# One expert chosen inside attention and the shared expert, and value blocks moved into waits of TensorE

## The chip, the core and the metric

The kernel is one program on one core of a Trainium2 chip. The core has a matrix engine (TensorE, PE in the profile; its weight loads are PEld), a vector engine (VectorE, DVE), a scalar engine (ScalarE, ACT), GpSimd (POOL) and SyncE (SP), which here issues most DMAs. Each runs its own list of instructions in order; they meet only at semaphores. The metric is the device time of one execution in microseconds, lower is better.

## The reference

x has 8 batches of 256 rows of 256 numbers (fp32); the context has 8 x 77 rows. Eight blocks follow each other, each adding to x a function of its layer norm:

```python
x = x + L0_xattn(norm(x), ctx, bias, mask)      # a0: 16 heads of 16, scores + bias
x = x + L0_ffn(norm(x))                         # f: gates, squared relu, row before
x = x + L1_xattn(norm(x), ctx)                  # f: gelu(x @ ctx.T) @ ctx
x = x + L1_ffn(norm(x))                         # e1: softmax over 8 experts, the top 2 (width 352)
x = x + L2_xattn(norm(x), ctx, mask)            # a2: 16 heads, causal, keys = values = ctx, @ W + b
x = x + L2_ffn(norm(x))                         # s2 and e2, below
x = x + L3_xattn(norm(x), ctx)                  # a3: 16 heads with Wq, Wk, Wv, Wo
x = x + L3_ffn(norm(x))                         # q3: int8 product
# L2_ffn, per row:
shared = swiglu(x, sg, su, sd)                  # width 512, all rows
logits = x @ gate_w.T                           # 8 experts
score  = sigmoid(max(logits))
routed = swiglu(x * score, rg[top], ru[top], rd[top])   # one expert of 8
out    = shared + routed
```

## The kernel before

The program is a row of stages: setup, a0, f, e1, a2, r2, s2, e2, a3, q3. Behind each stands `end_stage` (line 332 and around it), a barrier of four engines on `stage_done`: each drains, counts one up and waits for all four. SP waits for the same counter before it issues the loads of a stage.

**Attention** (a0, a2, a3) is a software pipeline of slots, written out by hand and the same loop on each engine (`for s in slots_of(stage)`). There are NU = 32 units, four to a batch; unit s (8 heads of 128 rows) has its scores in slot s, transposes in s + 2, values in s + 3. Functions of b give the slots of what is done once a batch: out-projection 4b + 7, addition of its sum to x (`add_sum`, line 952) and statistics 4b + 8, normalisation 4b + 9, transposes of the normalised rows 4b + 10 (the input of the next stage, in XT). a2 and a3 also gather the rows of the expert stage before them (`add_gathered`, slot 4b - 6, lines 999 and 1002), normalise (4b - 5) and transpose them (4b - 4), so their slots begin at -11. PSUM has 8 banks: scores use 0 to 3, transposed probabilities 4 and 5, outputs of the heads 6; bank 7 (BANK_X) is shared by queries, out-projection and transposes of rows, and `bank_x_free` waits until each of the last users has been copied out. Within a slot TensorE's order is scores, values, queries, out-projection, row transposes, unit transposes; VectorE's is addition of the sum, sums of the exponentials, biased scores and their maximum (lines 1021, 1025), scaled outputs (1044), statistics, gathered rows.

**Value blocks.** The values are spread to block matrices VP and VL before an attention: for each i in 0 to 3 TensorE multiplies by `firstrows` and `leftrows` into two banks (line 1454, eight records), VectorE copies them with masks (lines 982, 984). `blocks_psum` and `blocks_ready` count, four to a layer. For a2 all four stand at the end of f on TensorE, and on VectorE behind f's barrier; for a3 they stand in slot 0, before the queries of batch 0.

**Stage f** is another slot pipeline of 8 + 4 slots; in the last four the batches drain. In slot s TensorE does the second norm's transposes and the logits of batch s - 3 and the ranks of s - 4, VectorE `two_slots(s - 4)`, `add_mlp(s - 2)`, `two_experts(s - 3)`; `expert_tables` follows the loop.

**Expert stages** (e1, s2, e2) run `tile_pipeline`: tile i is loaded (or copied from XT in s2) in body i, multiplied by the two up weights in body i + 1 (line 1718), transposed in i + 2 (1726), multiplied by the down weight in i + 3 (1738). s2 is the shared expert over 16 tiles; in it VectorE also scales the rows of x (`rows_out_of_x`, 1321) and GpSimd scatters them for e2.

**r2, the routing stage** between a2 and s2: TensorE makes the transposed logits (line 1672) two batches at a time, ScalarE copies them, TensorE transposes them (1679), VectorE copies all, finds the best expert (`first_of`), ScalarE takes a sigmoid of the maximum; TensorE counts with a triangle and ones (1686, 1687), and VectorE makes the tables of tiles and slots. Meanwhile SP, behind a2's barrier, loads the shared expert's three weights (512 KB each) and the last routed expert's.

Of the kernel before, what the change touches and what calls it, by code (L numbers as in the profile page):

```python
# [11 lines left out]
ALU = mybir.AluOpType  # L12
# [3 lines left out]
P = 128  # L16
# [53 lines left out]
def build(nc, a):  # L70
    with ExitStack() as ctx:
# [58 lines left out]
        def carve(sizes, at=0):  # L130
# [37 lines left out]
        YG = {stage: [f.rearrange("p (t k d) -> p t k d", t=T, d=D) for f in pair] for stage, pair in YG.items()}  # L168
        shared_w = [W[:, 2 * k:2 * k + 2].rearrange("p a g d -> p (a g d)") for k in range(2)]
# [9 lines left out]
        LTs = tmp[0:E, 0:4 * S].rearrange("e (u n) -> e u n", u=2)  # L179
# [18 lines left out]
        FREE_BANKS = ((0, 1), (2, 3), (6, 7), (4, 5))  # L198
# [28 lines left out]
        lt_psum = sem("lt_psum"); lt_ready = sem("lt_ready"); lg_psum = sem("lg_psum")  # L227
# [18 lines left out]
            ("setup", "a0", "f", "e1", "a2", "r2", "s2", "e2", "a3", "q3"))}  # L246
# [42 lines left out]

        def batch_at(slot_of, s):  # L290

            b, j = divmod(s - slot_of(0), UNITS)
            return b if j == 0 and 0 <= b < B else None

        def slots_of(stage):

            return range(gather_slot(0, 0, 0, 1) if stage in FED_FROM else 0, transpose_slot(B - 1) + 1)
# [92 lines left out]
        def _(sp):  # L390
# [42 lines left out]
            square(3, "L2_WT")  # L433
            zero_rows(xs2, SLOTS["e2"])

            def expert_tiles(stage):
# [25 lines left out]
            expert_tiles("e1")  # L462
# [5 lines left out]
            for e in range(E - 1):  # L468
# [5 lines left out]
            for k, name in enumerate(("L2_sgT", "L2_suT")):  # L474
                sp.dma_start(shared_w[k].rearrange("p (g f) -> p g f", g=G),
                             a[name].rearrange("(g p) f -> p g f", p=P)).then_inc(shared_loaded, 16)
            sp.dma_start(shared_wd.rearrange("p (c d) -> p c d", c=4),
                         a["L2_sdT"].rearrange("(c p) d -> p c d", p=P)).then_inc(shared_loaded, 16)
            for k, name in enumerate(("L2_rgT", "L2_ruT")):
                sp.dma_start(l2_w(E - 1, k), a[name][E - 1].rearrange("(g p) f -> p g f", p=P)).then_inc(moe_loaded, 16)  # L480
            sp.dma_start(l2_wd(E - 1), a["L2_rdT"][E - 1].rearrange("(c p) d -> p c d", p=P)).then_inc(moe_loaded, 16)
# [19 lines left out]
        def _(pool):  # L501
# [189 lines left out]
            end_stage(pool, "r2")  # L691
# [13 lines left out]
        def _(act):  # L705
# [163 lines left out]
            def route(stage, first):  # L869
                for n in range(B // 2):  # L870
                    act.wait_ge(lt_psum, first + n + 1)
                    after(act, lg_psum, first + n - 1)
                    act.activation(LTs[:, n % 2], PS[0:E, 2 * (n % 2)], ACT.Copy).then_inc(lt_ready, 1)
                act.wait_ge(route_dve, 1)
                act.activation(score[:, :], top[:, 0], ACT.Sigmoid).then_inc(route_act, 1)
                end_stage(act, stage)

            def experts(stage):
# [4 lines left out]
                def body(i, live):  # L883
                    if live(0):
# [30 lines left out]
            route("r2", 0)  # L915
# [27 lines left out]
        def _(dve):  # L943
# [61 lines left out]
            def attention(stage):  # L1005
# [42 lines left out]
                for s in slots_of(stage):  # L1048
                    if s == 0 and stage == "a3":
                        for i in range(B // 2):  # L1050
                            value_blocks(2, i)
# [208 lines left out]
            expert_tables()  # L1260
            end_stage(dve, "f")

            def route():
                n_slots = SLOTS["e2"]
                every = slice(0, NT)
# [3 lines left out]
                dve.wait_ge(lg_psum, B // 2)  # L1269
                dve.tensor_copy(LG[:, :, :], PS[:, 1, 0:NT * E].rearrange("p (t e) -> p t e", t=NT))  # L1270
                dve.drain()
# [4 lines left out]


                dve.wait_ge(count_psum, 1)
                dve.tensor_copy(count[:, 0], PS[:, 3, 0:NT * E].rearrange("p (t e) -> p t e", e=E))
# [9 lines left out]
                dve.tensor_tensor(slot, slot, PS[:, 2, 0:NT * E].rearrange("p (t e) -> p t e", e=E), ALU.add)  # L1289
                dve.tensor_reduce(tiles_of[:, 0], whole[:, :, :], AX.X, ALU.add)  # L1290
                dve.drain()
                dve.tensor_copy(tiles_of[:, 1], tiles_of[:, 0])
                dve.drain()
                end = running_sums(tiles_of[:, 1], tiles_of[:, 2], E, lambda x, lo, hi: x[:, lo:hi])
                start = tiles_of[:, 3]
# [11 lines left out]
                dve.tensor_tensor(picked[:, 0], hot[:, 0], slot, ALU.mult)  # L1307
                dve.drain()
                dve.tensor_reduce(slot_f[:, 0], picked[:, 0], AX.X, ALU.add)
                dve.drain()  # L1310
                dve.tensor_copy(slot_u[:, 0:1], slot_f[:, 0:1])
                dve.wait_ge(route_act, 1)
                dve.tensor_tensor(RSTDS[:, :], RSTDS[:, :], score[:, :], ALU.mult)
                dve.drain()
                end_stage(dve, "r2")
# [495 lines left out]
```

## Time and profile before

| | us |
|---|---|
| timed runs, median of 3 (lowest, highest) | 1160.98 (1159.98, 1161.36) |
| the profiled execution: own time | 1159.67 |
| the profiled execution: span from first to last instruction | 1157.9 |
| TensorE busy in it | 918.1 (79%) |
| VectorE, ScalarE, GpSimd busy | 570.1, 450.0, 383.3 |
| mean granted TensorE clock | 0.882 of full speed |

The profile names an instruction group by its line in the kernel, engine, operation and operands, with a count, and in brackets the idle time of the engine before it and what ended that. DVEq or PEq L332 as a releaser is another engine's barrier. One matmul in fp32 shows as two records. The granted clock is 1.00 (2.4 GHz) or 0.50 (1.2 GHz) at any time; a stretch shows the mean. The terms of a change are differences within the span, so they apply to the execution's own time as they are.

### The profile page before, as it was taken

The page shows a single profiled execution, that of the slowest core. Times are in us where ns is not written, and L with a number is a line of the kernel's source. Part 1 is how long each engine was busy: PE and PEld are TensorE (multiplying, and loading weights), DVE is VectorE, ACT ScalarE, POOL GpSimd, SP SyncE. Part 2 cuts the span into 40 slices and gives each one's busy share as a digit, 9 for nine tenths or more (in the row PEclk, how much of TensorE's full clock was granted, in tenths as well). Part 3 has the DMA queues.
Part 4 walks back from the last instruction along what each step waited for, and adds up shares of the span by engine and source line. Part 5 has one row for each costly group of instructions (what it writes and reads, how often), then busy time and mean ns, then how long its engine had stood idle before and what let it go on. Part 6 is the DMA issues. An engine that isn't in the chain of part 4 may idle for free. (4 is left out here: it accounts for less than half of the span.)

```text
span 1157.9 us, 18872 instructions
## 1 busy us (share of the span) xinstructions
PE 918.1 (79%) x5686; PEld 617.3 (53%) x5687; DVE 570.1 (49%) x1290; ACT 450.0 (39%) x879; POOL 383.3 (33%) x725
## 2 busy tenths in 40 slices
PE   6688866886799999926777649997999977877763
PEld 4455544775666666714444415664666655545541
DVE  4778854674432212237998532221111125777774
ACT  4355534652132223205666422221222213555654
POOL 5656642455300000046875302110000022566550
PEclk9899987997599999966899869998999986797895
DMA  5599103011111111128310030001111110000002
GB/s 173 166 371 385 44 1 123 10 47 46 54 43 59 58 61 56 55 75 317 129 33 7 1 109 30 25 18 60 46 45 45 36 48 10 15 15 15 2 1 73
DMA packets 72860, 84.16 MB, mean 73 GB/s; under 512 B 8299, under 2 KB 64595, under 8 KB 72787
## 3 DMA queue, kind: packets, MB, share of 16 engines
q1 hardware_dynamic: 68179, 70.65, 18.2%
q0 software_dynamic: 4608, 12.59, 3.3%
q8 instruction: 39, 0.64, 0.2%
q14 instruction: 34, 0.28, 0.1%
HBM read 45.73 MB, written 37.49 MB: 72 GB/s over the span
## 5 line engine op out<-in xcount | busy, mean ns | idle before, releaser
L1718 PE MATMUL PS<-WE,tmp 128*128 x496 | 184.3, 515 | 0.0
L1334 DVE TENSOR_TENSOR tmp<-PS,tmp 128x352 f32<-128x352 f32 (+1 forms) x78 | 47.4, 608 | 264.7 <-ACT tmp L898 264.7
L573 POOL TENSOR_TENSOR tmp<-tmp,small 128x616 f32<-128x616 f32 x96 | 116.7, 1216 | 103.2 <-DVE small L1025 102.6
L898 ACT ACTIVATE tmp<-PS 128x352 f32<-128x352 f32 (+1 forms) x78 | 41.4, 531 | 217.7 <-PE PS L1718 217.7
L788 ACT ACTIVATE tmp<-PS 128x768 f32<-128x768 f32 x96 | 77.9, 811 | 114.5 <-PE PS L1500 113.1
L1718 PEld LDWEIGHTS PS<-WE,tmp 128*128 128x128 f32 x496 | 90.7, 193 | 59.3 <-issue 34.7
L1498 PE MATMUL PS<-ident,tmp 128*128 128x128 f32 x384 | 67.8, 305 | 45.8 <-POOL rsx L560 25.8
L1738 PE MATMUL PS<-WE,tmp 128*128 (+1 forms) x418 | 101.0, 380 | 2.1 <-DVE tmp L1346 2.1
L538 POOL DMA_INDIRECT WE<-ys,slot_u x32 | 32.7, 1021 | 203.0 <-DMA ys<-tmp 193.4
L1413 PE MATMUL PS<-ident,XN 128*128 128x128 f32 x208 | 40.8, 330 | 69.3 <-ACT XN L724 69.3
L724 ACT ACTIVATE XN<-X,SHIFTS,RSTDS 128x256 f32<-128x256 f32 x104 | 56.4, 592 | 79.8 <-POOL SHIFTS L518 79.8
L1435 PE MATMUL PS<-W,tmp 128*128 128x256 f32 x320 | 83.2, 406 | 2.3 <-ACT XT L731 2.3
L1498 PEld LDWEIGHTS PS<-ident,tmp 128*128 128x128 f32 x384 | 47.7, 153 | 64.4 <-POOL rsx L560 34.5
L1025 DVE TENSOR_REDUCE small<-tmp 128x8 f32<-128x616 f32 x96 | 76.3, 795 | 8.9
L1738 PEld LDWEIGHTS PS<-WE,tmp 128*128 128x128 f32 (+1 forms) x418 | 74.6, 190 | 10.9 <-issue 3.3
L1512 PE MATMUL PS<-tmp,VL 32*32 32x128 f32 x768 | 44.7, 306 | 41.6 <-ACT tmp L788 35.9
L1033 DVE TENSOR_REDUCE small<-tmp 128x8 f32<-128x616 f32 x96 | 75.0, 781 | 4.7 <-issue 3.7
L765 ACT ACTIVATE tmp<-tmp 128x616 f32<-128x616 f32 x96 | 68.4, 713 | 20.5 <-POOL tmp L573 19.8
L1413 PEld LDWEIGHTS PS<-ident,XN 128*128 128x128 f32 x208 | 27.1, 165 | 85.0 <-issue 66.8
L1435 PEld LDWEIGHTS PS<-W,tmp 128*128 128x128 f32 x320 | 61.1, 200 | 15.2 <-issue 7.6
L1718 PE MATMUL PS<-W,tmp 128*128 128x512 f32 x128 | 60.3, 617 | 8.1 <-ACT tmp L890 8.1
L893 ACT ACTIVATE tmp<-PS 128x256 f32<-128x256 f32 x62 | 23.8, 384 | 95.9 <-PE PS L1706 95.9
(254 smaller groups left out, 1652.9 us busy)
## 6 DMA issues: line engine op xcount, KB each, us to landing
xs_regions<-WE SPq DMA_DIRECT2D x11, 1536.0 KB, 13.5
ys<-tmp SPq DMA_DIRECT2D x62, 128.0 KB, 1.7
WE<-in_L_w SPq DMA_DIRECT2D x16, 352.0 KB
tmp<-xs_regions SPq DMA_DIRECT2D x39, 128.0 KB, 2.0
WE<-in_L_rgT SPq DMA_DIRECT2D x8, 512.0 KB
WE<-in_L_ruT SPq DMA_DIRECT2D x8, 512.0 KB
WE<-in_L_rdT SPq DMA_DIRECT2D x8, 512.0 KB
tmp<-xs SPq DMA_DIRECT2D x23, 128.0 KB, 2.0
```

Of the source, the lines that this page charges most:

```text
L573: pool.tensor_tensor(sc, sc, spread(mx[:, q], SK), ALU.add).then_inc(shifted, 1)
L724: last = act.activation(dst[:, t], X[:, row], ACT.Identity, scale=RSTDS[:, row:row + 1], bias=SHIFTS[:, row:row + 1])
L765: act.activation(SC[:, k % 4], SC[:, k % 4], ACT.Exp, scale=FAR if stage == "a3" else 1.0).then_inc(exp_done, 1)
L788: act.activation(PT[:, u % 4], PT_PSUM, ACT.Copy).then_inc(pt_ready, 1)
L1025: dve.tensor_reduce(mx[:, k % 2], sc.rearrange("p (h k) -> p h k", h=HG), AX.X, ALU.max, negate=True).then_inc(max_ready, 1)
L1033: dve.tensor_reduce(sm[:, q], SC[:, k % 4].rearrange("p (h k) -> p h k", k=SK), AX.X, ALU.add)
L1334: dve.tensor_tensor(HH[:, q, 0:F], PS[:, 2 * q + 1, 0:F], SL[:, q, 0:F], ALU.mult).then_inc(hh_ready, 1)
L1413: last = pe.transpose(PS[:, BANK_X, g * S + t * P:g * S + (t + 1) * P], src[:, t, g * P:(g + 1) * P], ident[:, :])
L1435: last = pe.matmul(PS[:, bank, t * D:(t + 1) * D], left[:, c, t * P:(t + 1) * P], right[:, c], start=c == 0, stop=c == G - 1)
L1498: pe.transpose(PT_PSUM[:, c * P:(c + 1) * P], p[:, c * PAIR:c * PAIR + P], ident[:, :])
L1718: last = pe.matmul(PS[:, 2 * q + k, 0:F], XS[:, q, c], w, start=c == 0, stop=c == G - 1)
L1738: last = pe.matmul(PS[:, 6, 0:D], HT[0:n, q, c], w, start=c == 0, stop=c == chunks - 1)
```

## The change

- The value blocks of a2 move into f's drain: on TensorE block i at the end of slot 8 + i, on VectorE block i at slot 9 + i (blocks 0 to 2), block 3 behind the expert tables. The banks are (0,1), (0,1), (2,6), (0,1), with two waits on `blocks_ready`.
- The logits of the second routed layer are made inside a2, a batch at a time in slot 4b + 11, in bank 7, by rows like those of f (line 1624); VectorE copies them behind the biased scores of that slot; `bank_x_free` waits for this copy too. a2 has one slot more.
- Stage r2 and its barrier go. The choice of the expert, the counts and the tables run in bodies 0, 1 and 2 of s2 (VectorE), body 1 (TensorE, in bank 7), body 1 (ScalarE). The sigmoid becomes a tanh with a scale and a shift on VectorE. `rows_out_of_x` moves two bodies later.
- Weights: a2's out-projection weight gets a place of its own (WO2) at the end of expert 6's region of WE; SP loads it and the shared expert's up weights in e1 behind the loads of tiles 0 and 1. During a2 SP loads six experts instead of seven; behind a2's barrier the shared down weight and the experts 6 and 7.
- The value blocks of a3 move to before the attention, right behind the values of the layer on TensorE, in banks (1,2), (3,7), (4,5), (6,0); VectorE copies them in slot -6, behind the statistics of batch 0; slot -4 on TensorE waits for two of them.

```diff
+        DRAIN_BANKS = ((0, 1), (0, 1), (2, 6), (0, 1))
+        EARLY_BANKS = ((1, 2), (3, 7), (4, 5), (6, 0))
...
+        def logits_slot(b):
+            return UNITS * b + 11
...
+            def second_weights():
+                sp.dma_start(WO2, a["L2_WT"].rearrange("(g p) n -> p g n", p=P)).then_inc(w_loaded, 16)
+                for k, name in enumerate(("L2_sgT", "L2_suT")):
+                    sp.dma_start(shared_w[k].rearrange("p (g f) -> p g f", g=G),
+                                 a[name].rearrange("(g p) f -> p g f", p=P)).then_inc(shared_loaded, 16)
...
+                    if behind_first and isinstance(i[0], int) and i[0] == 1:
+                        behind_first()
...
-            for e in range(E - 1):
+            for e in range(E - 2):
...
+                    if stage == "s2" and isinstance(i[0], int) and i[0] == 1:
+                        act.wait_ge(route_dve, 1)
+                        act.activation(score[:, :], top[:, 0], ACT.Tanh, scale=0.5).then_inc(route_act, 1)
...
                     if 0 <= s < NU:
                         biased_scores(s)
+                    bl = batch_at(logits_slot, s)
+                    if bl is not None and stage == "a2":
+                        dve.wait_ge(lg_psum, bl + 1)
+                        dve.tensor_copy(LG[:, bl * T:(bl + 1) * T], PS[:, BANK_X, 0:T * E].rearrange("p (t e) -> p t e", t=T)).then_inc(lg_copied, 1)
...
                         row_stats(norms + order["in", b], b)
+                        if b == 0 and stage == "a3":
+                            for i, banks in enumerate(EARLY_BANKS):
+                                value_blocks(2, i, banks)
...
+                if s > B:
+                    value_blocks(1, s - B - 1, DRAIN_BANKS[s - B - 1])
...
             expert_tables()
+            value_blocks(1, 3, DRAIN_BANKS[3])
             end_stage(dve, "f")
...
+                    if stage == "s2" and isinstance(i[0], int) and i[0] < 3:
+                        (one_expert, tiles_of_experts, slots_of_rows)[i[0]]()
+                    if stage == "s2" and live(2):
+                        rows_out_of_x(i[0] - 2, i[1], (i[2] - 1) * 16)
...
+                    after(pe, lg_copied, sent["lg"])
+
+                def next_logits(b):
+
+                    bank_x_free()
+                    if b == 0:
+                        pe.wait_ge(mask_loaded, 16 * 3)
+                    pe.wait_ge(xt_ready, norms + order["out", b] + 1)
+                    for t in range(T):
+                        for c in range(G):
+                            last = pe.matmul(PS[:, BANK_X, t * E:(t + 1) * E], XT[:, b, c, 1 + t * P:1 + (t + 1) * P], WR[:, c],
+                                             start=c == 0, stop=c == G - 1)
+                    sent["lg"] += 1
+                    last.then_inc(lg_psum, 1)
...
                     if 0 <= s < NU:
                         scores(s)
+                    bl = batch_at(logits_slot, s)
+                    if bl is not None and stage == "a2":
+                        next_logits(bl)
...
+                if s >= B:
+                    i = s - B
+                    if i in (1, 3):
+                        pe.wait_ge(blocks_ready, 4 + i - i // 2)
+                    value_blocks(1, i, DRAIN_BANKS[i])
             end_stage(pe, "f")
...
+            for i, banks in enumerate(EARLY_BANKS):
+                pe.wait_ge(v_ready, B // 2 + (i + 1 if i < 3 else 4))
+                value_blocks(2, i, banks)
             attention("a3")
```

## Rows read from the trace of the kernel before

**Rows 1.** Busy time by stretch: busy us (xcount) per engine, clock, DMA share.

```profile
300.80:314.80 14.00, 14.00 (x33) 10.60 (x33) 6.34 (x32) 0.31 (x1) 3.94 (x4) 0.50 0.11 38
566.50:615.20 48.70, 34.83 (x413) 22.03 (x409) 44.48 (x90) 31.63 (x66) 36.65 (x55) 1.00 0.10 28
693.60:788.00 94.40, 93.17 (x320) 55.85 (x320) 22.79 (x47) 23.16 (x48) 15.50 (x16) 0.97 0.06 22
```

**Rows 2.** Timeline, end of f and start of e1: start, us, engine.

```profile
279.13 1.12 PE L1413 MATMUL PS<-ident,tmp 128*128 128x128 f32 x4 [1.66 <-ACT tmp L724]
...
290.65 1.11 PE L1413 MATMUL PS<-ident,tmp 128*128 128x128 f32 x4 [3.35 <-ACT tmp L724]
...
298.66 0.59 PE L1633 MATMUL PS<-tmp 128*128 128x8 f32 x2 [3.25 <-DVE tmp L1169]
...
308.63 0.16 DVE L1225 SCALAR_TENSOR_TENSOR tmp<-tmp,regions 128x8 f32<-128x8 f32 x1
...
314.89 0.69 DVE L982 TENSOR_TENSOR WE<-PS,firstmask 128x512 f32<-128x512 f32 x1 [6.11 <-PEq L332]
...
315.84 1.52 SPq L451 DMA_DIRECT2D tmp<-xs_regions  x2
...
319.87 0.45 PE L1706 MATMUL PS<-ident,tmp 128*128 128x128 f32 x1 [5.06 <-DVE VL L984]
```

**Rows 3.** DMA issues: count, KB each, median us from issue to landing.

```profile
tmp<-xs_regions SPq DMA_DIRECT2D x39, 128.0 KB, 2.0
...
W<-in_L_sgT SPq DMA_DIRECT2D x1, 512.0 KB, 3.5
...
tmp<-in_L_sdT SPq DMA_DIRECT2D x1, 512.0 KB, 8.5
```

**Rows 4.** Timeline, two batches of a2, TensorE and VectorE.

```profile
581.85 1.99 PE L1435 MATMUL PS<-W,tmp 128*128 128x256 f32 x8
584.83 0.65 PE L1498 MATMUL PS<-ident,tmp 128*128 128x128 f32 x4 [0.99 <-ACT rsx L774]
...
585.94 0.68 DVE L952 TENSOR_TENSOR X<-X,PS 128x512 f32<-128x512 f32 x1
...
635.01 0.69 DVE L952 TENSOR_TENSOR X<-X,PS 128x512 f32<-128x512 f32 x1 [1.48 <-PE PS L1435]
```

**Rows 5.** Timeline, the routing stage from end to end.

```profile
670.09 0.60 ACT L731 ACTIVATE XT<-PS 128x512 f32<-128x512 f32 x1 [1.27 <-PE PS L1413]
...
684.86 0.46 PE L1686 MATMUL PS<-tmp 128*128 128x128 f32 x2 [2.72 <-DVEq L1275]
...
693.67 9.98 PE L1718 MATMUL PS<-W,tmp 128*128 128x512 f32 x16 [8.13 <-ACT tmp L890]
```

**Rows 6.** Timeline, logits in f's drain, and a2's last out-projection.

```profile
293.55 1.85 PE L1624 MATMUL PS<-WR,XT 128*128 128x8 f32 x8
...
295.44 0.17 DVE L1162 COPY LG<-PS 128x16 f32<-128x16 f32 x1 [0.69 <-PE PS L1624]
...
660.18 3.75 PE L1435 MATMUL PS<-W,tmp 128*128 128x256 f32 x8 [0.78 <-ACT XT L731]
664.04 0.69 DVE L952 TENSOR_TENSOR X<-X,PS 128x512 f32<-128x512 f32 x1 [5.44 <-PE PS L1435]
```

**Rows 7.** Timeline, head of a3.

```profile
944.39 0.69 DVE L974 COPY WE<-PS 77x512 f32<-77x512 f32 x1 [1.04 <-PE PS L1427]
...
950.50 1.09 PE L1413 MATMUL PS<-ident,XN 128*128 128x128 f32 x4 [6.14 <-ACT XN L724]
...
952.20 0.76 DVE L1002 TENSOR_TENSOR X<-X,WE 128x256 f32<-128x256 f32 x2 [4.76 <-DMA WE<-ys,slot_u]
...
965.03 3.62 PE L1443 MATMUL PS<-XT,W 128*128 128x256 f32 x8
...
969.43 0.54 PE L1489 MATMUL PS<-KBD,tmp 32*128 32x154 f32 x8 [0.78 <-ACT tmp L744]
```

**Rows 8.** Timeline, a value block in the setup.

```profile
25.66 1.03 PE L1454 MATMUL PS<-WE,firstrows 77*128 77x256 f32 x4
```

More of the change, by code:

```diff
@@ L295, in slots_of @@
         def slots_of(stage):
-            return range(gather_slot(0, 0, 0, 1) if stage in FED_FROM else 0, transpose_slot(B - 1) + 1)
+            return range(gather_slot(0, 0, 0, 1) if stage in FED_FROM else 0, transpose_slot(B - 1) + (2 if stage == "a2" else 1))
         def norm_order(stage):
@@ L867, in _ @@
             end_stage(act, "f")
[L869 to L876, printed above, removed]
             def experts(stage):
@@ L1294, in route @@
                 end = running_sums(tiles_of[:, 1], tiles_of[:, 2], E, lambda x, lo, hi: x[:, lo:hi])
-                start = tiles_of[:, 3]
+                start, slot = tiles_of[:, 3], count[:, 3]
                 dve.tensor_tensor(start, end, tiles_of[:, 0], ALU.subtract)
@@ L1327, in body @@
                 def body(i, live):
-                    if stage == "s2" and live(0):
-                        rows_out_of_x(i[0], i[1], i[2] * 16)
                     if live(1):
@@ L1350, in experts @@
                 end_stage(dve, stage)
-            for i, banks in enumerate(FREE_BANKS):
-                value_blocks(1, i, banks)
             slots_of_results()
@@ L1530, in attention @@
                 for s in slots_of(stage):
-                    if s == 0 and stage == "a3":
-                        for i in range(B // 2):
-                            pe.wait_ge(v_ready, B // 2 + i + 1)
-                            value_blocks(2, i)
+                    if s == in_transpose_slot(0) and stage == "a3":
+                        pe.wait_ge(blocks_ready, 10)
                     if s == 0 and stage != "a2":
@@ L1660, in _, with counts @@
                     transpose_rows(F_NORM["ffn", s - 1])
-            for i, banks in enumerate(FREE_BANKS):
-                if i == 3:
-                    pe.wait_ge(rank_taken, B)
-                value_blocks(1, i, banks)
-            end_stage(pe, "f")
-            def route(stage, first):
-                for n in range(B // 2 + 1):
-                    if n < B // 2:
-                        after(pe, lt_ready, first + n - 1)
-                        for c in range(G):
-                            last = pe.matmul(PS[0:E, 2 * (n % 2)], WR[:, c], XT[:, 2 * n:2 * n + 2, c, 1:S + 1],
-                                             start=c == 0, stop=c == G - 1)
-                        last.then_inc(lt_psum, 1)
-                    if n > 0:
-                        pe.wait_ge(lt_ready, first + n)
-                        for t in range(2 * T):
-                            at = ((n - 1) * 2 * T + t) * E
-                            last = pe.transpose(PS[:, 1, at:at + E], LTs[:, (n - 1) % 2, t * P:(t + 1) * P], ident[0:E, 0:E])
-                        last.then_inc(lg_psum, 1)
+                if s >= B:
[3 more added lines that the diff above has]
+                    value_blocks(1, i, DRAIN_BANKS[i])
+            end_stage(pe, "f")
+            def counts():
                 pe.wait_ge(tri_ready, 2)
@@ L1685, in route @@
                 every = taken[:, :, :].rearrange("p t e -> p (t e)")
-                pe.matmul(PS[:, 2, 0:NT * E], tri, every, start=True, stop=True)
-                pe.matmul(PS[:, 3, 0:NT * E], ones, every, start=True, stop=True).then_inc(count_psum, 1)
-                end_stage(pe, stage)
+                pe.matmul(PS[:, 7, 0:NT * E], tri, every, start=True, stop=True)
+                pe.matmul(PS[:, 7, NT * E:2 * NT * E], ones, every, start=True, stop=True).then_inc(count_psum, 1)
             def experts(stage):
@@ L1719, in body @@
                         last.then_inc(h_psum, 1)
+                    if stage == "s2" and isinstance(i[0], int) and i[0] == 1:
+                        counts()
                     if live(2):
```

58 lines of the change are left out of this document (23 added, 35 removed).

## The prediction

> **What bounds the kernel now.** One core, and TensorE has most of the time, but the share says little, because the program is a row of stages with a barrier behind each. So I read stage by stage: first the stretches with the granted clock, then the timeline around each barrier that the diff touches, asking what ends the last wait there. Four places matter. In the drain of stage f, TensorE runs four value blocks alone for 14.0 us at a granted clock of 0.50 [rows 1]; then VectorE empties them, with TensorE waiting until 319.87 [rows 2]. In attention a2 VectorE is the bound: 44.5 of 48.7 us busy, at clock 1.00 for TensorE [rows 1]. Between the evacuation of a2's last transposed rows, 670.09 to 670.69, and the shared expert's first matmul at 693.67 lies the routing stage, a serial chain of 23 us [rows 5]. At the head of a3 TensorE works through the value blocks and queries until 968.7 while the others wait; the first scores run at 969.43 [rows 7].
>
> **Part 1, blocks in f's drain.** A block costs 14.0 / 4 = 3.5 us at the low clock. Block 0 goes in front of the transposes that before waited 1.66 us: 3.5 - 1.66 = 1.8 us of delay for all that follows. Blocks 1 and 2 go where TensorE waited 3.35 and 3.25 us, so 0.2 us more at most [rows 2]. They also want VectorE in slots 9 to 11, where it waits for TensorE; 0. Block 3 hides under the expert tables, whose last operation ended at 308.8. VectorE then evacuates one block instead of four: (319.8 - 314.9) / 4 = 1.2 us. End of f: 308.8 + 2.0 + 1.2 = 312.0 instead of 314.9, so -2.9. Behind it e1's first transposes waited 5.0 us for VectorE; now they wait for the first tile instead: SP issued it 1.0 us behind the barrier, it lands after 2.0 [rows 2, 3], about 3.2 with the semaphores, so -1.8. Together **-4.7**. New on SP in e1: three weight loads (256 + 512 + 512 KB) between the issues of tiles 1 and 2. Tile 2 is wanted some 5 us later, loads like these took 3.5 to 8.5 us [rows 3]: 0 to 1.5, taken **+0.5**; only e1's first rounds can feel it.
>
> **Part 2, the routing stage goes.** 693.67 - 670.69 = 23.0 us are removed [rows 5]. What stands there now: TensorE waits for all three shared weights. Two are loaded early, the third (512 KB) is issued only at a2's end, first of seven in SP's queue. The first of such a row of loads took 3.5 us, the third 8.5 [rows 3]: 3.6 us exposed with the start of the matmul, at most 8.6; I take 3.6, as nothing is ahead of it. The choice of the expert (some 3 us on VectorE) hides under this wait; the tanh and a table load on ScalarE hide under the first unit's matmuls (16 records of two units took 9.98 us); the rest of VectorE's chain (from the counts on it took 693.67 - 684.86 = 8.8 us with all its waits [rows 5]) runs beside units 0 to 2, and VectorE was busy for only 22.8 of this stage's 94.4 us [rows 1], and the scatters move two units later, far from the barrier. The two counts cost TensorE 2 x 0.46 = 0.9 us [rows 5]. Net -23.0 + 3.6 + 0.9 = **-18.5**.
>
> **Part 3, logits in a2, the expensive part.** In slot 4b+11 the order on TensorE is scores, logits, values, out-projection (batch b+1), transposes. Logits and out-projection share bank 7, so the out-projection now waits until VectorE has copied the logits, and VectorE copies them only behind that slot's biased scores. Before, TensorE ran ahead: out-projection at 581.85, while VectorE, busy with that slot's scores until 585.94, found the sum ready there and added it without a wait [rows 4]. After: the copy at 585.94 takes 0.17, the semaphore about 0.1; from the out-projection's start to the addition it took 664.04 - 660.18 = 3.86 us at the low clock [rows 6], and half the matmul time (1.75) less at full clock, 2.1. VectorE has nothing to do meanwhile and is the bound: 0.27 + 2.1 = 2.37 us lost at full clock, 0.27 + 3.86 = 4.1 at low clock, in each of the four slots that follow an addition of gathered rows (slots 11, 15, 19, 23). TensorE then idles from about 582.8 (581.85 + 0.9 of logits) to 586.2, 3.4 us, where its wait was 0.99 (584.83). Behind waits of 3.35, 3.25 and 6.14 us it runs at half the clock [rows 2, 7], behind 0.99 it did not [rows 4]. So I take 3.5 a slot, near the upper end: 14.0 (9.5 to 16.5). In slots 27 and 31 VectorE already waited 1.48 for the out-projection: 2.37 - 1.48 = 0.9 each, 1.8. In the tail everything is serial and at low clock: logits 1.85, copy and semaphores 0.3, in front of the last out-projection, and the same again for the last batch behind the last evacuation [rows 6]: 2 x 2.2 = 4.4. Sum **+20.2** (15.7 to 22.7). A lower bound of 6 is kept as a rival below. The expert weights that a2 streams fall by 1.5 MB; no wait for them is seen: 0.
>
> The Trainium skill ("TensorE: Matmul & The Clock Gate", the section on HAM oscillation) says that waits between bursts throttle the clock again so that each burst starts cold; that speaks against part 3, and with it in every one of the four slots the term would be 22.7.
>
> **Part 4, head of a3.** The value blocks move behind the values of layer 3, ended by 944.4, into TensorE's wait of 6.1 us [rows 7]. TensorE comes there from uninterrupted work, so I take full clock; that such blocks run at it shows in the setup, four records in 1.03 us with the last one's latency [rows 8], against 3.5 / 2 = 1.75 at half. A block is eight records, half of 3.5: 1.75 us, 7.0 in all, 944.4 to 951.4. The transposes of batch 0 wait for them from 950.5: +0.8. Evacuation 0.6 us later (952.6), queries 2.0 at full clock (965.03 to 968.7 was low), evacuation and start of scores 0.75: scores at 955.4, 14.0 earlier. VectorE takes the four blocks (4 x 1.2) from 947.5, ready at 952.6, before the scores want the banks, and delays the addition of batch 1 (952.20) by 0.5. That addition's rows are then late by about 1 us against the shifted order. If the clock falls in the thin work behind 952, two more are lost. I take **-12.0** (-10 to -13.5). VectorE-bound a3 then runs as before, only earlier, since its gathers have landed.
>
> **Sum.** -4.7 + 0.5 - 18.5 + 20.2 - 12.0 = -14.5 against the profiled execution's 1159.67: 1145.2. The timed runs lie 0.3 to 1.7 us above that execution, so I add 0.8: **1146**.
>
> **Rivals.**
> A, the copy doesn't hold the out-projection: were VectorE's backlog absorbed (gaps of TensorE and ScalarE filled later), part 3 would cost the two tails and little else, 4.4 + 1.6 = 6: 1146 - 14 = 1132. Against it: 44.5 of 48.7 busy leaves no slack [rows 1].
> B, a2 falls to the low clock for good and TensorE becomes the bound. In the VectorE-bound stretch TensorE was busy 34.8 of 48.7 us (three batches of 16.2) at full clock, 0.72 [rows 1]; at half clock that at most doubles, to 1.43 of the period, +7.0 us a batch. Its waits don't grow, so I take 5 a batch: 35 over seven, less the 7 that I count already, +28 and 1174, slower than before. It turns slower from a low clock held over three batches (3 x 5 = 15). For it: from 301 to 315 the clock stayed at 0.50 under 14 us of work [rows 1]. Against it: before, a2 kept clock 1.00 with TensorE busy for 0.72 of the time.
> C, late weights: the third shared weight lands like its like at 8.5, not 3.5, and tile 2 of e1 waits 1.5: +6, 1152.
> D, the clock rises in f's drain. The rows say no: value blocks ran 14.0 us on end at 0.50 [rows 1]; what VectorE's tables then bound would start earlier by 1.8 + 1.5: 1143. The Trainium skill (same page, "What's actually happening") says activity releases the throttle; by that these blocks should have sped up, and the trace disagrees.
>
> **Chances.** Forecast 0.65 (own range 1140 to 1151), A 0.10, B 0.07, C 0.09, D 0.09. 1134 to 1154 leaves out A and B and little else. A difference under 0.2% (2.3 us) can't be told from none here: faster 0.91, same 0.03, slower 0.06.
>
> **What would show it.** f's end near 312, e1's first transposes near 315. In a2: a VectorE wait of 2.3 to 4 us before each addition of the sum from the second on, TensorE waiting for VectorE's copy before the out-projection, windows of the four batches longer by 2.4 to 4 with a clock under 1.00. From a2's last evacuation to the first shared matmul about 6 us (2.2 + 3.6). Value blocks behind the last layer's values at clock 1.00, the first scores 11 to 14 us behind the start of the last copy of values (969.43 - 944.39 = 25.0 before). I am wrong if the out-projection finds its bank free, if the third weight lands late, or if a3 gives the earlier start back at a gather.

## The result: faster by 0.7%, and the profile after

The changed kernel takes 1152.15 us (median of 5, 1149.82 to 1156.12), the kernel before 1161.09 in the same series; the ratio is 0.9931, with a 95% interval of 0.9908 to 0.9954. So it is faster by 8.9 us, where 15 were forecast. The profiled execution (1156.12, span 1154.4) is the longest of the five, so I took a second profile (run e1 below, span 1152.6) and use both. Of the two meanings of e1 I write "stage e1" for the expert stage and "run e1" where the second profile could be meant.

The windows of the changed kernel answer to [rows 1]. The first covers three batches of a2, the second one batch of a3; columns as there.

```profile
568.30:631.30 63.00, 45.32 (x434) 30.65 (x433) 46.39 (x96) 30.69 (x66) 35.55 (x54) 0.83 0.07 20
...
992.89:1016.17 23.28, 17.97 (x148) 12.30 (x147) 16.32 (x31) 11.72 (x19) 13.03 (x25) 0.74 0.04 12
```

In a2 VectorE works 46.4 us in three batches of 63.0 us together. The window of before in [rows 1] is 1.6 us shorter than its three batches; over all three VectorE worked 46.0 of 50.3 us:

```profile
569.28:619.61 50.33, 35.12 (x416) 22.02 (x412) 46.02 (x95) 31.72 (x67) 36.66 (x56) 1.00 0.10 28
```

So its work has hardly grown, and its waits have. The second window reaches from a3's first sum to its second, at a clock of 0.74; its twin before took 21.36 at 0.82.

The timeline at the end of f and the start of stage e1, for [rows 2]:

```profile
278.13 1.91 PE L1466 MATMUL PS<-WE,firstrows 77*128 77x256 f32 x4
279.84 1.91 PE L1466 MATMUL PS<-WE,leftrows 77*128 77x256 f32 x4
...
291.61 1.12 PE L1425 MATMUL PS<-ident,tmp 128*128 128x128 f32 x4 [1.53 <-ACT tmp L734]
...
309.58 0.16 DVE L1232 SCALAR_TENSOR_TENSOR tmp<-tmp,regions 128x8 f32<-128x8 f32 x1
309.82 0.69 DVE L985 TENSOR_TENSOR WE<-PS,firstmask 128x512 f32<-128x512 f32 x1
...
314.40 0.66 PE L1719 MATMUL PS<-ident,tmp 128*128 128x128 f32 x2 [8.87 <-DMA tmp<-xs_regions]
```

The first block stands in the drain at half clock, the wait of 3.35 us behind it has shrunk to 1.53, the tables end 0.95 us later than before, and stage e1 begins 5.5 us earlier, waiting for its first tile now. But between block 0 and block 1 the clock was not the one of before. Windows of the changed kernel's profile, then a window and rows of run e1's, the second profile of the same kernel:

```profile
284.00:287.00 3.00, 3.00 (x24) 2.85 (x24) 1.43 (x6) 0.38 (x1) 0.43 (x1) 1.00 0.03 5
291.60:310.00 18.40, 13.93 (x48) 11.77 (x48) 12.00 (x55) 2.19 (x3) 8.74 (x9) 0.50 0.20 71
```

```profile
277.00:314.00 37.00, 29.08 (x96) 23.87 (x94) 20.73 (x90) 5.83 (x10) 14.73 (x19) 0.50 0.15 51
...
276.10 1.12 PE L1425 MATMUL PS<-ident,XN 128*128 128x128 f32 x4 [4.63 <-ACT XN L734]
...
292.23 1.11 PE L1425 MATMUL PS<-ident,tmp 128*128 128x128 f32 x4
...
310.21 0.16 DVE L1232 SCALAR_TENSOR_TENSOR tmp<-tmp,regions 128x8 f32<-128x8 f32 x1
...
315.05 0.66 PE L1719 MATMUL PS<-ident,tmp 128*128 128x128 f32 x2 [8.89 <-DMA tmp<-xs_regions]
```

From 284.0 to 287.4 the clock was 1.00, in run e1's profile it never was. TensorE had worked without a wait since 277.2 in the one and since 276.1 in the other, so its work does not tell the two apart. Counted from the transposes just ahead of block 0 (276.35 before, 277.22 and 276.10 in the changed kernel's two profiles):

| to | before | changed | run e1 |
|---|---|---|---|
| the transposes with the wait of 3.35 us | 14.3 | 14.4 | 16.1 |
| the last operation of the tables | 32.3 | 32.4 | 34.1 |
| stage e1's first transposes | 43.5 | 37.2 | 38.9 |

One batch of a2, for [rows 4]:

```profile
580.20 1.06 PE L1491 MATMUL PS<-WR,XT 128*128 128x8 f32 x8
...
585.28 0.17 DVE L1064 COPY LG<-PS 128x16 f32<-128x16 f32 x1
...
585.60 3.75 PE L1447 MATMUL PS<-WE,tmp 128*128 128x256 f32 x8 [3.63 <-DVE LG L1064]
...
589.46 0.69 DVE L955 TENSOR_TENSOR X<-X,PS 128x512 f32<-128x512 f32 x1 [4.01 <-PE PS L1447]
```

TensorE has the logits by 581.3, makes the values, and waits 3.63 us for VectorE's copy; then its out-projection takes 3.75 us instead of 1.99, and VectorE, whose sum was ready before, waits 4.01 us. That row comes in all four slots (2.22 at full clock in the two later slots).

From a2's last transposed rows to the shared expert, for [rows 5]:

```profile
685.23 0.60 ACT L741 ACTIVATE XT<-PS 128x512 f32<-128x512 f32 x1 [1.27 <-PE PS L1425]
...
687.86 0.17 DVE L1064 COPY LG<-PS 128x16 f32<-128x16 f32 x1 [6.77 <-PE PS L1491]
688.16 0.37 SPq L487 DMA_DIRECT2D tmp<-in_L_sdT  x1
...
692.21 6.05 PE L1731 MATMUL PS<-W,tmp 128*128 128x512 f32 x8 [4.39 <-DMA tmp<-in_L_sdT]
```

The 23.0 us of the routing stage are 6.4 now, 2.2 of them the last logits and 4.4 the wait for the third shared weight, which landed 4.0 us behind its issue.

The head of a3, for [rows 7]:

```profile
944.24 1.03 PE L1466 MATMUL PS<-WE,firstrows 77*128 77x256 f32 x4
...
952.53 1.97 PE L1455 MATMUL PS<-XT,W 128*128 128x256 f32 x8 [0.78 <-ACT XT L741]
...
956.47 1.10 ACT L734 ACTIVATE XN<-X,SHIFTS,RSTDS 128x256 f32<-128x256 f32 x2 [4.09 <-POOL SHIFTS L529]
957.48 0.57 ACT L754 ACTIVATE tmp<-PS 128x512 f32<-128x512 f32 x1
...
958.20 0.54 PE L1515 MATMUL PS<-KBD,tmp 32*128 32x154 f32 x8 [3.70 <-ACT tmp L754]
```

The blocks run at full clock (0.86 us apart, 1.71 before). The queries are done by 954.5, but ScalarE copies them only at 957.48: in its order batch 1's normalisation stands first, and waits for statistics of gathered rows.

Where the 3.5 us between the two profiled spans (1157.9 and 1154.4) come from, by marks in both traces:

| stretch | before | after | difference | forecast |
|---|---|---|---|---|
| up to f's sum of batch 2 (224 us), no edit in it | | | +0.8 | 0 |
| from there to stage e1's first transposes | 95.8 | 89.5 | -6.3 | -4.7 |
| to a2's first scores (stage e1) | 195.9 | 196.3 | +0.4 | +0.5 |
| a2 to its last transposed rows | 154.9 | 175.1 | +20.2 | +18.0 |
| to the first shared matmul | 23.0 | 6.4 | -16.6 | -17.2 |
| to e2's first transposes (s2, counts) | 100.7 | 101.3 | +0.6 | +0.9 |
| to a3's keys (e2) | 138.7 | 139.6 | +0.9 | 0 |
| to a3's first scores | 36.4 | 25.1 | -11.3 | -12.0 |
| to a3's last sum | 160.3 | 165.9 | +5.6 | 0 |
| to the end | 28.2 | 30.3 | +2.1 | 0 |

(The 2.2 us for the last batch's logits, forecast under part 3, lie in the fifth row.) The last row is not in the second profile (28.2 there), the one above it is (165.8). The second row is -6.3 from a mark just ahead of block 0 too, and -4.6 in the second profile.

### The profile page after: what moved, and what is told of

Read it like the earlier page. It is cut to its first block and busy times, and to the rows that moved or that the text cites. A ratio compares the mean times of both kernels' runs of the same rounds, so it can differ in the third digit from the quotient of the medians.

```text
span 1154.4 us, 18959 instructions
## 1 busy us (share of the span) xinstructions
PE 917.6 (79%) x5718; PEld 625.3 (54%) x5719; DVE 570.6 (49%) x1298; ACT 445.6 (39%) x874; POOL 382.6 (33%) x725
## 3 DMA queue, kind: packets, MB, share of 16 engines
q1 hardware_dynamic: 68179, 70.65, 18.5%
## 5 line engine op out<-in xcount | busy, mean ns | idle before, releaser
L584 POOL TENSOR_TENSOR tmp<-tmp,small 128x616 f32<-128x616 f32 x96 | 116.6, 1215 | 114.5 <-DVE small L1028 113.9
L1524 PE MATMUL PS<-ident,tmp 128*128 128x128 f32 x384 | 70.3, 313 | 39.2 <-POOL rsx L571 24.8
L1524 PEld LDWEIGHTS PS<-ident,tmp 128*128 128x128 f32 x384 | 50.5, 159 | 58.9 <-POOL rsx L571 34.0
L1538 PE MATMUL PS<-tmp,VL 32*32 32x128 f32 x768 | 43.5, 299 | 40.4 <-ACT tmp L798 35.8
L775 ACT ACTIVATE tmp<-tmp 128x616 f32<-128x616 f32 x96 | 68.5, 713 | 17.3 <-POOL tmp L584 16.8
L1447 PE MATMUL PS<-W,tmp 128*128 128x256 f32 x256 | 67.2, 409 | 1.6 <-ACT XT L741 1.6
L1024 DVE TENSOR_TENSOR tmp<-PS,tmp 128x616 f32<-128x616 f32 x64 | 50.2, 784 | 16.3 <-PE PS L1515 16.0
## 6 DMA issues: line engine op xcount, KB each, us to landing
xs_regions<-WE SPq DMA_DIRECT2D x11, 1536.0 KB, 13.7
```

What stands on the lines that cost most here:

```text
L584: pool.tensor_tensor(sc, sc, spread(mx[:, q], SK), ALU.add).then_inc(shifted, 1)
L775: act.activation(SC[:, k % 4], SC[:, k % 4], ACT.Exp, scale=FAR if stage == "a3" else 1.0).then_inc(exp_done, 1)
L1447: last = pe.matmul(PS[:, bank, t * D:(t + 1) * D], left[:, c, t * P:(t + 1) * P], right[:, c], start=c == 0, stop=c == G - 1)
L1524: pe.transpose(PT_PSUM[:, c * P:(c + 1) * P], p[:, c * PAIR:c * PAIR + P], ident[:, :])
L1538: pe.matmul(PS[at, BANK_OT, cols], VL[at, b * G + g, at], p[at, CHUNKS * P:(CHUNKS + 1) * P], start=True, stop=False)
```

## The experiments

Twelve runs in three series (e1 to e4 on one chip, e5 to e8 and e9 to e12 on another), each series beside the kernel before. Ratios are to that kernel, with a 95% interval; runs of different series are better compared by them (0.1% is 1.2 us). The edits are shortened, and words stand in them for the operations that they name.

**e1, the changed kernel again.**

> The changed kernel as it is, for the spread of its time and a second profile. The first profile was of an execution of 1156.1 us, the longest of five (1149.8 to 1156.1). Theory N (chance in the clock): in the second profile a2 repeats to 0.5 us (additions 20.2 us apart more than before, last shared-weight wait 4.4 us), and what differs lies in a3 (first scores to last addition, 165.9 us in the first profile, 160.3 before) and in the final stores; total 1150 to 1154. Rival R (the change itself lengthens a3): a3 takes 165 to 167 us again and the total is 1152 to 1156.

1154.35 us (1153.04 to 1155.14), ratio 0.9934 (0.9921 to 0.9947). In a2 the additions wait 4.01, 4.00, 4.01, 4.01, 2.22, 2.22 us as before; the last shared weight is waited for 4.32 us. a3 takes 165.8 us from the first scores to the last sum. Its total and a3 both speak for R, but the later runs show that a3's length is not the change's alone (below).

**e2, logits in another bank.**

```diff
-    matmul(PS[:, BANK_X, t * E:(t + 1) * E], ...)      # behind scores(s); bank_x_free waits for lg_copied
+    matmul(PS[:, 0, 480 + t * E:480 + (t + 1) * E], ...)   # ahead of scores(s); only scores wait for lg_copied
```

> The logits of a2 are written to unused columns of bank 0, ahead of that slot's scores, so that the out-projection waits for no copy. Theory H (the shared bank holds the out-projection): the waits of VectorE for the out-projection (4.0 us in four slots, 2.2 in two) go back to none and 1.5; a2's batches last 16.7 us instead of 20.9, and the total falls by 16 to 18 us, to 1134 to 1137. Rival W (the work of the logits itself, or weights, or a clock that is low for another reason costs the time): less than 5 us are gained.

1139.07 us (1137.48 to 1144.81), ratio 0.9820 (0.9797 to 0.9843): 15.3 us less than e1 on the same chip, a little under the range, and far above what W allows. By the profiles 13.6 of them lie between a2's first sum and its last; another 3.5 lie in a3, which the edit does not touch and which ran at the higher clock here (162.3 us instead of 165.8). The timeline of TensorE and VectorE in the batch shown above:

```profile
579.04 1.99 PE L1447 MATMUL PS<-WE,tmp 128*128 128x256 f32 x8
...
582.83 0.17 DVE L1064 COPY LG<-PS 128x16 f32<-128x16 f32 x1
582.91 0.68 DVE L955 TENSOR_TENSOR X<-X,PS 128x512 f32<-128x512 f32 x1
```

The out-projection runs ahead of the copy again, at full clock, and the sum is added without a wait; these batches last 16.7 us. One of the later ones took 19.4: VectorE waited 2.48 us in it for an out-projection at half clock, which the forecast for this run had not.

**e3, the copy first.** The bank stays shared; on VectorE only the place of the copy in its slot changes.

```diff
+    copy of the logits                # wait lg_psum, copy, lg_copied
     reciprocal_sums(s - 2)
     biased_scores(s)
-    copy of the logits
```

> Same bank as in the changed kernel, but VectorE copies the logits at the start of the slot, ahead of the sums and the biased scores. Theory H: what costs is the place of the copy behind 2.7 us of VectorE work; TensorE has the logits done 4 us before the slot begins, the out-projection can start 2.7 us earlier, the addition waits for 0 to 1.3 us instead of 4.0, and the total falls by 12 to 17 us, to 1135 to 1140. Rival: the coupling by the bank costs whatever the place, under 5 us are gained.

1133.53 us (1130.30 to 1138.81), ratio 0.9767 (0.9744 to 0.9789): 20.8 us less than e1, more than expected. In the profiles a2 gives 17.2 of them and a3, at the higher clock as in e2, 3.5. Its windows and timeline:

```profile
564.60:614.80 50.20, 37.28 (x434) 25.11 (x433) 45.89 (x97) 31.14 (x66) 36.61 (x56) 1.00 0.10 27
```

```profile
578.73 0.14 DVE L1060 COPY LG<-PS 128x16 f32<-128x16 f32 x1
...
579.02 1.97 PE L1447 MATMUL PS<-WE,tmp 128*128 128x256 f32 x8 [1.26 <-DVE LG L1060]
581.35 0.68 DVE L955 TENSOR_TENSOR X<-X,PS 128x512 f32<-128x512 f32 x1
```

The three batches take 50.2 us with their logits (63.0 in the changed kernel), at clock 1.00. TensorE still waits for the copy, but 1.26 us instead of 3.63, and nobody waits for TensorE. So in this profile the shared bank costs next to nothing; the copy's place behind 2.5 us of VectorE's work (582.75 to 585.28 in the changed kernel) was the cost. (e9 below shows where it still costs.) From the first sum to the last, a2 takes 114.1 us here, 117.6 in e2, 131.6 in the changed kernel.

**e4, the wait filled.**

```diff
+    if b < 4:
+        for n in range(26):
+            pe.transpose(PS[:, BANK_X, 0:P], ident[:, :], ident[:, :])
     logits of batch b
```

> In four slots TensorE makes 26 transposes of a constant in front of the logits (about 2.9 us at full clock, results overwritten), so that its wait for VectorE's copy shrinks from 3.6 us to under 1. Theory C (the wait of 3.6 us is what halves the clock for the out-projection): the eight records of the out-projection take 2.0 us instead of 3.75, the addition waits 2.2 us instead of 4.0 in each of the four slots, the total falls by 6 to 7 us. Rival: the clock falls for another reason or the added work delays the chain; the addition still waits 4.0 or more and the total stays or rises by up to 8 us.

1147.96 us (1142.09 to 1152.75), ratio 0.9879 (0.9856 to 0.9903), 6.4 us less than e1 although TensorE has 104 transposes more; a3 took its longer time here too (166.2 us), so the gain is a2's. Its timeline, a later batch:

```profile
599.10 3.06 PE L1492 MATMUL PS<-ident 128*128 128x128 f32 x26
...
604.27 1.97 PE L1448 MATMUL PS<-WE,tmp 128*128 128x256 f32 x8 [0.61 <-DVE LG L1065]
...
606.34 0.69 DVE L956 TENSOR_TENSOR X<-X,PS 128x512 f32<-128x512 f32 x1 [2.22 <-PE PS L1448]
```

With 0.61 us of idle time ahead of it the out-projection runs at full clock, and VectorE waits 2.22 us instead of 4.01. (In one of the four slots it was 3.24, with a record time of 2.99.) So of the 4.0 us of a slot 2.2 are the coupling and 1.8 the clock that TensorE's own wait cost: theory C.

**e5 and e10, part 1 undone**, in the changed kernel and in the kernel with both repairs (e8). The blocks and their two operations each stand where they stood before, in banks (0,1), (2,3), (6,7), (4,5):

```diff
-    if s >= B: value_blocks(1, s - B, DRAIN_BANKS[s - B])      # TensorE, in the drain
     end_stage(pe, "f")                                          # four blocks in front of it again
```

> The changed kernel with part 1 undone: the four value blocks of a2 stand at the end of stage f again, on VectorE behind its barrier; all else as changed. Theory: part 1 alone is worth what the traces show between e1's first transposes (5.5 us) less the tile that now waits behind three weights on SP, so e1 starts 5 to 6 us later and the total rises by 4.5 to 6 us over the changed kernel. Rival: the stretch is hidden by the loads of e1, under 3 us.

> Both repairs, but part 1 undone. Beside the changed kernel part 1 was worth 1.1 to 3.3 us by the medians (5.5 to 6.8 us at e1's first transposes), with 162 us in a3 in one profile and 166 in the others. Theory T (the start of e1 counts in full, the rest was chance in a3's clock): the total rises by 4.5 to 6 us over the repaired kernel. Rival: the earlier start is given back somewhere behind e1, and the total rises by under 3 us.

e5: 1155.43 us (1150.94 to 1160.94), ratio 0.9939 (0.9920 to 0.9959), which is only 1.1 to 3.3 us above the changed kernel (0.6 to 0.9 by the ratios): the rival, by its number. e10: 1139.86 (1136.06 to 1142.36), ratio 0.9816 (0.9797 to 0.9835), 5.0 above e9 on the same chip: in T's range. The stretch itself agrees in all traces: from f's sum of batch 2 to stage e1's first transposes 95.8 us in e5 and e10, as before, and 89.5 and 89.3 in the changed kernel and e9. The totals do not resolve it. In e5's profile a3 took 161.8 us, 4 less than in the changed kernel's, which hides most of it there. Between e9's and e10's profiles the 6.5 us of the stretch, 6.5 us less in a2 (113.9 from the first sum to the last, 120.4 in e9) and 3.9 more in a3 (165.6 against 161.7), with 1.1 elsewhere, make the 5.0; neither a2's nor a3's part is the edit's, so that T's number came out is partly luck.

**e6 and e11, part 4 undone**, likewise:

```diff
-    value_blocks(2, i, EARLY_BANKS[i])     # behind the layer's values; VectorE in slot -6
+    if s == 0 and stage == "a3": wait v_ready; value_blocks(2, i)      # TensorE; VectorE in slot 0
```

> The changed kernel with part 4 undone: the value blocks of a3 stand in slot 0 again, in front of the first queries. In both profiles of the changed kernel the first scores came 11.2 us nearer to the stage's start, but from there to the last addition a3 took 165.8 us, 160.3 in the kernel before. Theory G (the early start is partly given back inside a3): the total rises by only 6 to 9 us and a3 takes 160 to 162 us from the first scores again. Rival K (the whole gain stays, the longer a3 has another cause): the total rises by 10.5 to 12 us and a3 takes 165 to 166 us.

> Both repairs, but part 4 undone. In the profiles the first scores then come 10.4 us later behind the start of the keys (35.5 against 25.1 us) and a3 takes 162 us either way, when the clock does not fall to 0.74 in its second batch. Theory: part 4 is worth its full head, the total rises by 9 to 11 us. Rival G (part of it is always given back inside a3): 6 to 8.5 us.

e6: 1162.05 us (1156.57 to 1164.24), ratio 1.0001 (0.9988 to 1.0014), 7.7 to 9.9 above the changed kernel. e11: 1142.57 (1137.57 to 1148.35), 7.7 above e9. e11's ratio is 0.9840 (0.9811 to 0.9868). Both totals fall into the range of G. But what G says, that an early start is given back inside a3, the profiles show only in part, and e6's profile is of the fastest of its twelve executions (1156.57), 5.5 us under their median. From the keys to the last sum a3 takes 197.6 us in e6 and 197.4 in e11, 187.2 in e8, 186.8 in e9, 191.0 and 190.9 in the changed kernel: part 4 is worth 10.2 to 10.6 us where a3's second batch runs at the higher clock, and 6.6 where it does not. From the first scores to the last sum a3 took 162.0 us in both e6 and e11, and 161.7 to 162.9 in six of the seven profiles with part 4 at the higher clock: nothing is given back there (the seventh is e12, below). e11's total is only 7.7 above e9's because e9 lost 6.0 us more in a2 (120.4 against 114.4); by the ratios it is 12 us above e8.

**e7, a semaphore for the down weight.**

```diff
-    pe.wait_ge(shared_loaded, 16 * 3)      # ahead of s2
+    pe.wait_ge(shared_loaded, 16 * 2)      # ahead of s2
+    if i[0] == 3: pe.wait_ge(down_loaded, 16)      # ahead of the first down product
```

> The changed kernel, but the shared expert's third (down) weight has a semaphore of its own: TensorE starts the up products with the two weights loaded in e1 and waits for the down weight only in front of the first down product. Theory: the wait of 4.4 us for that weight is exposed, and what is late next is ScalarE's copy of the first tile, done 0.4 us behind the barrier's other work, so 3.0 to 3.6 us are gained. Rival: the copy, the choice of the expert or the table load of 1.3 us on ScalarE take its place, under 1.5 us.

1149.94 us (1147.00 to 1152.32), ratio 0.9891 (0.9871 to 0.9911): 2.2 to 4.4 us less than the changed kernel. The timeline shows what is late next:

```profile
687.56 6.56 PE L1731 MATMUL PS<-W,tmp 128*128 128x512 f32 x8 [1.13 <-ACT tmp L891]
```

4.85 us lie between the last row transposes (682.71) and this matmul, 8.10 in the changed kernel (684.11 to 692.21): 3.25 gained, as expected. From there to a3's keys it took 0.6 to 0.8 us longer than in the changed kernel's two profiles.

**e8 and e9, both repairs** (e3's and e7's edits), in two series.

> The two repairs together: logits copied at the start of the slot on VectorE, and a semaphore of its own for the down weight. Theory: the two lie in different stages and add up, 1133.5 less 3.3: 1129 to 1132. Rival: the earlier start of the shared expert is lost at a later wait (the routed experts' weights, the scatters), 1132 to 1135.

> The kernel with both repairs once more, as the base for the three that follow on the same chip: 1130 to 1134, and a3 takes 162 to 163 us from the first scores to the last addition (162.1 in its first profile).

1132.14 us (1130.00 to 1133.35), ratio 0.9736 (0.9715 to 0.9757), and 1134.86 (1132.57 to 1136.81), ratio 0.9775 (0.9758 to 0.9793). e8's time lies just outside the range of its theory, in its rival's. Its ratio is 0.3% under e3's, which is 3.6 us, but the two intervals overlap. The profiles decide for the theory: the first shared matmul comes 3.4 us nearer to a2's last transposed rows than in e3, and from it to a3's keys it is 240.5 us in both, so nothing is given back. e9 is the same kernel and missed its range by 0.9 us, and a3 its own by 0.3 (161.7). In e9's profile a2 took 120.4 us from the first sum to the last, 114.4 in e8's. Two rows of e9's timeline:

```profile
560.59 3.44 PE L1447 MATMUL PS<-WE,tmp 128*128 128x256 f32 x8 [1.26 <-DVE LG L1060]
...
612.00 3.75 PE L1447 MATMUL PS<-WE,tmp 128*128 128x256 f32 x8 [1.26 <-DVE LG L1060]
```

Behind the wait of 1.26 us, where e3 and e8 show 1.97, the out-projection ran at or near half clock twice here (3.44 and 3.75), and VectorE then waited 1.13 and 1.45 us for it; e12 has one such slot (3.36). So a copy at the head of the slot makes the wait short, but does not make the clock sure.

**e12, the queries' copy first**, on top of both repairs.

```diff
-    if s == 0 and stage != "a2": queries(0)                                # ScalarE
+    if s == (-1 if stage == "a3" else 0) and stage != "a2": queries(0)
```

> Both repairs, and ScalarE copies the first queries of a3 one slot earlier, ahead of the normalisation of batch 1, which waits for that batch's gathered rows. Theory B (with part 4, batch 1's gather and normalisation are what is late next, and hold the first queries back): the wait of TensorE for this copy (3.7 us) goes to under 1, the first scores come 2.5 to 3 us earlier, but ScalarE's copy of the scores stands behind that normalisation still, so the total falls by 1 to 1.5 us. Rival: the copy was not what was late, first scores within 0.5 us.

1131.13 us (1127.92 to 1134.41), ratio 0.9746 (0.9727 to 0.9766), 3.7 less than e9. Its timeline:

```profile
932.79 0.60 ACT L754 ACTIVATE tmp<-PS 128x512 f32<-128x512 f32 x1 [2.15 <-PE PS L1455]
933.53 0.54 PE L1515 MATMUL PS<-KBD,tmp 32*128 32x154 f32 x8 [0.78 <-ACT tmp L754]
934.73 1.09 ACT L734 ACTIVATE XN<-X,SHIFTS,RSTDS 128x256 f32<-128x256 f32 x2 [1.34 <-POOL SHIFTS L529]
935.73 0.66 ACT L764 ACTIVATE tmp<-PS 128x616 f32<-128x616 f32 x1
936.51 0.80 DVE L1020 SCALAR_TENSOR_TENSOR tmp<-PS,tmp 128x616 f32<-128x616 f32 x1 [3.59 <-ACT tmp L764]
```

The first scores come 22.2 us behind the keys (25.1 in e9), but ScalarE's copy of them is held by that same normalisation, so VectorE starts only 1.3 us earlier: the head is as B says. But B's 1 to 1.5 us in total did not come: at the end of a3 nothing is left of it, 186.8 us from the keys to the last sum, as in e9. The difference in time is a2's (115.8 us here, 120.4 in e9), not this edit's. Its median is the lowest of the study, but it is no better than e8 (ratio 0.9736) within the intervals.

## Why the prediction was right, and where it was off

It was 6.2 us too low, with the time inside its range. The four parts, and the waits that they add or remove, are as forecast. That the total came so near is partly luck: a clock that I had ruled out gave 1.6 us back, against terms that I had at nothing.

**Part 1** (-4.7 + 0.5). The mechanism was right, and its sum holds where its clock does: in the profiles of runs e1 and e2, with the drain at 0.50 throughout, the tables ended 1.8 us later (2.0 forecast) and stage e1's first transposes came 4.6 to 4.7 us earlier. In the changed kernel's own profile it was 0.1 and 6.3. What I had wrong there is the premise that the drain stays at 0.50: the clock rose for 3.4 us behind block 0, and the 1.8 us of delay "for all that follows" were caught up with. So rival D came in part, not in the blocks as it says but right behind the first. The rise stands in nine of the eleven profiles with part 1 (6.2 to 6.5 us gained; not in the runs e1 and e2), and in none of the three without it (before, e5, e10). That 14.0 us of value blocks ran at 0.50 [rows 1] was no proof for the new order. Stage e1 lost 0.4 us by the table, 0.5 forecast.

**Part 2** (-18.5). From the last transposed rows to the shared expert -16.6, less the 2.2 that I booked in part 3, so -18.8, and +0.6 for the counts in s2: -18.2. The wait for the third weight was sized at 3.6 and measured 4.4; e7 took it away and gained 3.25. Rival C did not come: the weight landed 4.0 us behind its issue, and stage e1 lost 0.4 us, not 2.

**Part 3** (+20.2). Measured 20.2 up to the last transposed rows and 2.2 for the last logits: 22.4. The mechanism is as forecast, slot for slot; e2 and e3 take it away from two sides. What was mis-sized is the 3.5 us a slot between the bounds 2.37 and 4.1. The traces have 20.8 to 21.1 us a batch instead of 16.7 to 17.0: 3.8 to 4.4, at the upper bound, 16.8 in all instead of 14.0. I had mixed full and half clock; all four slots were at half, in both profiles. (The two later slots cost 0.7 together, not 1.8, and the tail 5.0, not 4.4.) The rows that I drew the clock from were weaker than I took them for: the waits of 3.35 and 3.25 us [rows 2] stand in a drain that was at 0.50 already ahead of them. Also the 16.2 us that I took for a batch under rival B is 16.7 to 17.0 in the trace, which changes nothing else. Here the Trainium skill ("TensorE: Matmul & The Clock Gate", the section on HAM oscillation) says that a burst behind a wait starts cold. The trace agrees: behind waits of 3.4 to 3.8 us the out-projection took 3.75 us in all four slots, and e4 shows the other side, 1.97 behind 0.61. A short wait was no promise of full clock, though (3.44 and 3.75 us behind 1.26 in e9). Rival A (the copy holds nothing) is refuted by e2 and e3: without the long hold a2 is 13.6 and 17.2 us shorter. Rival B fell too: outside these waits a2 kept its clock (0.83 over three batches, 1.00 in e3).

**Part 4** (-12.0). The head gave -11.3. I had 14 with the clock and took 2 off; what really held the first queries is batch 1's normalisation on ScalarE: the first scores came at 958.2, 2.8 us behind my 955.4. I had counted batch 1 only as half a microsecond on VectorE. e12 moves the copy past it. The step that did not hold in the measured executions is the sentence behind: "VectorE-bound a3 then runs as before, only earlier". In the changed kernel's two profiles a3 took 5.6 and 5.5 us longer than in the profile of before, 165.9 and 165.8. Of that, 1.1 to 1.4 lie in the first batch, 1.8 to 1.9 in the second and 2.3 to 3.1 in the last, each time at a lower clock, with VectorE as busy as before (16.3 us in the second batch, of 21.4 before and 23.3 after). a3 is not bound by VectorE alone: at a mean clock of 0.74 TensorE has 18.0 of 23.3 us of work in that batch. The second batch is 23.2 us (clock 0.74) in four profiles with the early blocks (changed, e1, e4, e10) and 20.3 to 20.6 in seven (e2, e3, e5, e7, e8, e9, e12; 0.92 in all). Kernels with the same code there stand in both groups (the changed kernel and e5, e9 and e10), so the 2.8 us are not a fixed price of part 4. Without part 4 it was 21.4, 20.4 and 20.1 (before, e6, e11); three profiles are too few to say that it can't be low there. The last batch was 13.7 to 14.6 us at a clock of 0.64 to 0.76 in every profile but that of the kernel before (11.43 at 1.00), with part 4 and without (e6: 13.95 at 0.76). So part 4 is not what lengthened it; whether the one profile of before was an exception, or another part of the change does it, is not shown. What decides the clock in these stretches stays open.

So of the 6 us, 2.2 are part 3, 0.7 part 4's head, 0.3 part 2, 0.9 a half-clock start of e2 that I had at nothing, and 1.5 to 5.6 a3 (161.8 us in e5, 165.9 in the changed kernel, 160.3 before), against 1.6 that part 1 gave more. The profiled executions scatter as much as these terms, so the split is an estimate from them.

## What to carry to other kernels

When a result is put into a buffer that another product needs, cost it by the place of its copy in the copying engine's order, not by the copy: here 0.17 us behind 2.5 us of other work cost 17 us, and with the same copy at the head of the slot a2's batches took as long as in the kernel before (e3). A wait on TensorE can be paid twice, once as time and once at half clock behind it (2.2 and 1.8 us in e4's account); price both, and take the upper bound when the wait is like those behind which the trace already shows the lower clock. Work that is moved into a gap can change the clock of what stands behind it: here that was worth 1.7 us, and two profiles of one kernel differ in it. And before an edit is given a few microseconds of the total, look in the profiles at the stages that it does not touch.

## What was unexpected in the hardware

- 104 more transposes on TensorE made the kernel 6.4 us faster (e4 against e1), by keeping the clock: 1.97 instead of 3.75 us for the product that everybody waited for, in three of four slots.
- In nine of eleven profiles with a value block in the middle of f's drain the clock rose to 1.00 for about 3.4 us behind it. In the changed kernel's it fell back to 0.50 at 287.4, although TensorE had not waited since 277.2. In the other two it stayed at 0.50 under the same work.
- The same code in a3 ran its second batch in 20.4 or in 23.2 us, at clocks of 0.92 and 0.74, from one profile to the next. The time of the changed kernel spreads by 6.3 us over five executions, that of the kernel before by 2.4 over the five beside it and by 7.3 over the twenty of e5's series. A difference of 3.7 us between two such kernels by their medians (e12 and e9) came from stages that the edit does not touch.
